# Routed expert weights read from the float32 tables, and one-hot rows scaled on ScalarE

## The diff under test

The casts and their device memory copies are taken out, with GpSimd's wait for them. The indexed weight transfers read the float32 tables, and convert on the way. ScalarE scales the one-hot rows, after every second Silu of the shared stage. Wait conditions are otherwise as before.

```diff
-                def cast(n):
-                    e, i = divmod(n, 3)
-                    g.dma_start(wb_d[i][e * P:(e + 1) * P, :], (gatew, upw, downw)[i][e * P:(e + 1) * P, :]).then_inc(s_cast, 16)
-                def one_hot_tokens(t):
...
-                    g.tensor_scalar(mv4[:, :, 0, :], om, pnum1, None, ALU.mult)
-                    g.tensor_scalar(mv4[:, :, 1, :], om, float(t), None, ALU.mult)
-                    g.drain().then_inc(s_mov, 1)
-                for n in range(8):
-                    cast(n)
-                g.wait_ge(s_const, 48)
-                for t in range(NT):
-                    one_hot_tokens(t)
-                    cast(8 + t)
-                for n in range(8 + NT, 3 * NEXP):
-                    cast(n)
...
-                g.wait_ge(s_cast, 16 * 3 * NEXP)
...
                 g.indirect_dma_start(
-                    out=wset[st][n], out_offset=None, in_=wb_d[n],
+                    out=wset[st][n], out_offset=None, in_=(gatew, upw, downw)[n],
                     in_offset=bass.IndirectOffsetOnAxis(ap=widx[:, i:i + 1], axis=0),
...
+                def one_hot_tokens(t):
+                    om = ohm[t % 2].rearrange("p (k m) -> p k m", k=TOPK)
+                    mv4 = mov[t % 2].rearrange("p (k v m) -> p k v m", k=TOPK, v=2)
+                    a.wait_ge(s_oh, t + 1)
+                    if t >= 2:
+                        a.wait_ge(s_tab, t - 1)
+                    a.activation(mv4[:, :, 0, :], om, AF.Identity, bias=f32(0.0), scale=pnum1)
+                    a.activation(mv4[:, :, 1, :], om, AF.Identity, bias=f32(0.0), scale=float(t)).then_inc(s_mov, 1)
...
                         a.activation(gf[n % 2], bank(2 * (ft % 2)), AF.Silu, bias=f32(0.0),
                                      scale=f32(1.0)).then_inc(s_ssi, 1)
+                        if ft % 2 == 1 and 0 <= slot_of(u, ft) < NT:
+                            one_hot_tokens(slot_of(u, ft))
```

More of the change, by code:

```diff
@@ L94, in build_nc @@
     xt_d = nc.dram_tensor("xt_d", [NSPAN, P, 8 * 512], BF16, kind="Internal").ap()
-    wb_d = [nc.dram_tensor(n, [NEXP * P, 8 * D], BF16, kind="Internal").ap() for n in ("gate_d", "up_d", "down_d")]
     ctx = contextlib.ExitStack()
@@ L216, in build_nc @@
         s_oh, s_mov, s_tab, s_gidx = sem("one_hot"), sem("one_hot_tokens"), sem("slot_tokens"), sem("slot_rows")
-        s_cast, s_trash = sem("weights_cast"), sem("spare_rows")
+        s_trash = sem("spare_rows")
         s_sw = [sems("shared%d_w" % e, 3) for e in range(2)]
```

## The program it belongs to

```python
xn = layernorm(x)
# attention over features: a 64x64 matrix for each head
z = softmax(einsum('byq,byk->bkq', q, k) / 8)
attn = merge(einsum('byz,bvy->bvz', z, v)) @ Wo.T
# experts
topk_idx, tw = route(xn, router_w, bias)         # 4 of 16 experts
combine = (one_hot(topk_idx, E) * tw[..., None]).sum(1)
h = einsum('td,edf->etf', xn, gate_w)
u = einsum('td,edf->etf', xn, up_w)
y = einsum('etf,efd->etd', silu(h) * u, down_w)
routed = einsum('etd,te->td', y, combine)
sh = silu(xn @ sh_gate_w) * (xn @ sh_up_w) @ sh_down_w
out = x + attn + routed + sh
```

## Baseline

| | |
|---|---|
| profiled execution, its time / span of its slowest core | 3276.06 / 3274.5 us |
| spans of the 8 cores | 3213.1 to 3274.5 us |
| TensorE matmul busy | 2756.2 us (84%) |
| VectorE, ScalarE, GpSimd busy | 784.7, 617.4, 803.5 us |

### One profiled run, no edit

The page is one execution under the profiler, slowest core; times in us unless marked ns, Lnnn a source line. Parts: engine busy times, 40 slices in busy tenths (PEclk is TensorE's granted clock), DMA queues, the critical chain, the costliest instruction groups (busy, mean ns, idle before and its releaser), DMA issues.

```text
span 3274.5 us, 48855 instructions; the slowest of 8 cores (3213.1 to 3274.5 us)
## 1 busy us (share of the span) xinstructions
PE 2756.2 (84%) x18776; PEld 1788.2 (55%) x18950; DVE 784.7 (24%) x1676; ACT 617.4 (19%) x1142; POOL 803.5 (25%) x680
## 2 busy tenths in 40 slices
PE   2588759585858488299999999999999999999997
PEld 1343324232323243046777777767767777777775
DVE  2444102121111111012222222222222222222222
ACT  2532000000000000012222222222222222222221
POOL 0000000222121220003333343334333333343331
PEclk7899879897979799699999999999999999999999
DMA  8869972898989899955565554554574647445743
GB/s 189 258 154 149 120 127 71 116 148 115 141 122 130 133 136 124 124 220 140 148 149 144 153 137 92 143 149 77 145 223 73 150 75 220 79 73 79 219 74 59
DMA packets 100480, 440.25 MB, mean 134 GB/s; under 512 B 39952, under 2 KB 40208, under 8 KB 86928
## 3 DMA queue, kind: packets, MB, share of 16 engines
q0 software_dynamic: 74944, 360.60, 60.0%
q1 hardware_dynamic: 25312, 76.52, 7.5%
HBM read 825.77 MB, written 217.84 MB: 319 GB/s over the span
## 4 chain that ended last, share of the span: by engine, by line
PE 71%; issue 10%; another core or an unknown queue 7%; POOLq 3%; DMA 3%; DVE 1%; POOL 1%; ACT 1%; SPq 1%; DVEq 0%; ACTq 0%
PE pheap L616 33%; PE pheap L635 16%; PE pheap L571 9%; PE pheap L553 7%; POOLq L332 3%; DMA heap<-x 3%; PE pheap L598 2%; POOL heap L331 1%; PE pheap L423 1%; PE pheap L487 1%; PE pheap L528 1%; SPq L260 0%; ACT heap L646 0%; ACT heap L725 0%
## 5 line engine op out<-in xcount | busy, mean ns | idle before, releaser
L616 PE MATMUL pheap<-heap 128*128 128x256 bf16 x10112 | 1129.2, 274 | 35.1 <-DVE heap L842 31.2
L616 PEld LDWEIGHTS pheap<-heap 128*128 128x128 bf16 x10112 | 990.6, 98 | 177.4 <-issue 42.5
L635 PE MATMUL pheap<-heap 128*128 128x512 bf16 x2449 | 541.5, 379 | 4.2
L553 PE MATMUL pheap<-heap 128*128 128x512 bf16 x2003 | 480.6, 400 | 69.8 <-DVE heap L804 66.8
L842 DVE TENSOR_TENSOR heap<-pheap,heap 128x256 bf16<-128x256 f32 x632 | 267.7, 425 | 893.3 <-ACT heap L725 868.7
L366 POOL DMA_INDIRECT out<-heap x158 | 252.3, 1597 | 640.8 <-DMA out<-heap 500.8
L725 ACT ACTIVATE heap<-pheap 128x256 bf16<-128x256 f32 x632 | 241.9, 384 | 884.9 <-PE pheap L616 843.6
L571 PE MATMUL pheap<-heap 128*128 128x512 bf16 x1506 | 346.3, 391 | 73.9 <-DVE heap L821 71.8
L635 PEld LDWEIGHTS pheap<-heap 128*128 128x128 bf16 x2528 | 244.0, 98 | 279.7
L553 PEld LDWEIGHTS pheap<-heap 128*128 128x128 bf16 x2048 | 210.4, 103 | 334.0 <-issue 115.3
L571 PEld LDWEIGHTS pheap<-heap 128*128 128x128 bf16 x1536 | 154.1, 100 | 265.4 <-issue 93.9
(11 more groups left out here) (133 smaller groups left out, 1105.0 us busy)
## 6 DMA issues: line engine op xcount, KB each, us to landing
heap<-x SPq DMA_DIRECT2D x64, 512.0 KB, 10.2
gate_d<-gatew POOLq DMA_DIRECT2D x16, 2048.0 KB, 22.6
up_d<-upw POOLq DMA_DIRECT2D x16, 2048.0 KB, 22.2
down_d<-downw POOLq DMA_DIRECT2D x16, 2048.0 KB, 22.0
out<-heap SPq DMA_DIRECT2D x32, 512.0 KB, 14.0
xn_d<-heap SPq DMA_DIRECT2D x33, 256.0 KB, 5.7
xt_d<-heap SPq DMA_DIRECT2D x8, 1024.0 KB, 8.4
heap<-xt_d SPq DMA_DIRECT2D x8, 1024.0 KB, 17.5
```

Of the source, the lines that this page charges most:

```text
L553: mm = t.matmul(bank(b + i), wsh[h][i][:, c * FF + ft * P:c * FF + (ft + 1) * P], xs[sp % 2][:, c * 512:(c + 1) * 512], start=(c == 0), st ...
L616: mm = t.matmul(bank(ft % 2, MT, MT * i), ww[:, c * FF + ft * P:c * FF + (ft + 1) * P], xT[j % 2][:, c * MT:(c + 1) * MT], start=(c == 0), ...
L635: mm = t.matmul(bank(b + half), gp[j % 2][:, f * MT + a * P:f * MT + (a + 1) * P], wd[:, f * D + half * 512:f * D + half * 512 + 512], sta ...
```

## Measured

New time over old: 0.9525, so faster.

The changed kernel took 3121.14 us against 3278.01 us (medians), 157 us less; the ratio is 0.9525 (95% interval 0.9495 to 0.9555), or 4.75% faster. The experiments ran on another chip, where the kernel before took 3299.7 to 3324.9 us. In some executions a die shows a lower clock and a longer time, so the ratios, ranges and traces shown use executions, or the cores of a die, without that.

A forecast was written before the change was run, and what follows sets the result against it. The prediction took TensorE to be held by GpSimd's queue where the change acts. From 3274 us it took off 350 us for the shared stage and added 315 us for the routed stage: about 3240 us, range 3130 to 3380.

The forecast's parts named there:

- Shared stage: From 299 to 1489 us: removing the casts and moving one-hot rows to ScalarE was to give back 340 to 360 us.
- stalls at the start: Early shared stage: the float32 shared weights were still to fill the transfer engines until about 350 us.
- the stage without stalls: Shared stage: eight spans of up and down products need 786 us; 820 allowed with slot tables and the clock's recovery.
- the order in GpSimd's queue: Shared stage: slot-table products wait for one-hot rows that sit behind a cast of 18.10 us.
- Routed stage: After the shared stage: reloading tables of twice the bytes at expert changes was to cost together about 315 us.
- the price of a boundary: At each expert change in the routed stage: TensorE stalls about 20 us, with 2 or 3 more for the clock.
- Three tables: At each expert change: three 2.1 MB tables take about 47 us at 134 GB/s; the addition behind them ends at about 53.
- 15 equal boundaries: Routed stage: 15 expert changes at 22 us each make 330 us, less 31 that are partly there already.
- The likeliest case: Whole kernel: 350 us gained in the shared stage, about 315 lost in the routed stage, about 3240 us; faster 0.58.
- The clock's part: At each expert change in the routed stage: 2 or 3 us more for the clock.
- 15 us at the start of the stage: Start of the routed stage: 15 us more, added once to the cost of the expert changes.
- The way to a slower end: Routed stage: 60 us for three tables, or neighbouring reloads, cost 32 us or more a boundary; near 3380 us, slower 0.34.

## Afterwards

### Why the prediction was right in direction and wrong in size

**The main cause, as measured.** The gain is the shared stage: without casts it takes 791 us instead of 1190, with TensorE busy throughout, and the routed stage starts 396 us earlier on the core that had been slowest. Against that the routed stage takes 180 us longer on that core (core 2) and 263 us longer on the core that is slowest now (core 6). Every change of expert fetches 12.6 MB of float32 where it fetched 6.3 MB of bfloat16, and TensorE stops behind the addition that is queued after these fetches: 176.8 us of waits on core 2, 247.6 us on core 6. The net is 157 us.

**Shared stage: mechanism half right, gain too small.** I expected 340 to 360 us back, mainly since the slot-table products waited for one-hot rows standing behind casts in GpSimd's order; 396 us came back. The step that failed here is that I kept 10 to 30 us of stalls at the start, from the shared weights' own float32 transfers, and allowed 820 us for the stage without stalls, partly for a clock that recovers from them. After the change the transfer engines fall idle at about 312 us, TensorE waits for almost nothing, and the stage takes 791 us at a granted clock of 1.00, where the clock had been 0.85. The stalls at the start had been the casts' as well.

I also gave the order in GpSimd's queue too much weight. In the kernel before, TensorE's 195.4 us of waits for one-hot rows were about half of what came back; 138.6 us were waits behind additions to the input rows, and some 60 us the lower clock (850.9 us busy instead of 791). With the casts put back, all in a row, and the one-hot rows left on ScalarE the kernel took 3515 to 3535 us against 3300 to 3325 before, as casts and input rows then shared the transfer engines packet for packet, 26 KB against 4 KB, and TensorE waited 572 us behind additions to input rows. With the one-hot rows back on GpSimd and no casts, the ratio to the kernel before was 0.9557 against 0.9525 for the whole change, with overlapping intervals. So the wait that the profile named was real, but it was not the limit: the casts' load on the transfer engines was. GpSimd's pauses between casts seem to have left the input rows some room (in the kernel before, 4192 packets of their queue to 2108 of the casts' from 650 to 1200 us).

**Routed stage: right mechanism, cost mis-sized.** I wrote that an addition would queue behind three reloaded tables, hold its result buffer and stop TensorE at each change of expert. That is what the trace shows, and both tests bear it out: with seven result buffers and earlier gathers, waits of 176.8 us gave way to some 70 us on the same core number (2), and with half the bytes 247.6 us fell to 48.1 us on core 6. One end is open: with seven buffers and earlier gathers cores 0 to 3 took 2932 to 2966 us instead of 3058 to 3068, but the slowest core, 7, still took 3114.6 us, and no run shows what holds it. The Trainium skill, "DMA: Bandwidth & Descriptors", section "SWDGE vs HWDGE vs iDMA", says that transfers that convert or accumulate can only be issued by GpSimd and that its path has one queue; the trace agrees, in that an addition takes 5 to 6 us alone and 38 to 50 us from the first table's issue when the tables are ahead of it.

The step that failed, and most of the miss, is the price of a boundary: about 315 us were to be lost in this stage, and core 2 lost 180. Its terms:

- Three tables were to take 47 us, priced at 134 GB/s from a stretch in which casts into device memory and other transfers took part. On core 2, which the sum was made for, the addition landed 39 to 42 us after the first table's issue instead of 53; less the 5 to 6 us of an addition alone, the tables took about 34 us, an estimate. As TensorE can go on until about 33 us, most of the stall goes with it: at a boundary that does not follow directly on another, TensorE waited 7 to 10 us instead of 20.
- I counted 15 equal boundaries. Core 2 has 15, but four of them follow directly on another and cost 18 to 19 us each; all its waits for an addition are 176.8 us, where 15 times 20 is 300. Core 6 has 13, and 247.6 us, since seven of them follow directly on another, at 21 to 26 us each, and since its fetches take longer. The likeliest case left neighbours out; they were named only for the slower end.
- The clock's part, 2 or 3 us for a boundary, was right: on core 2 TensorE's busy time in the routed stage rose from 1728.7 to 1763.2 us, 34 us for 15 boundaries.
- 15 us at the start of the stage came to 7 us on core 2 (4.9 for the first down weights, 2.4 for a gather).

Together, 34 us of busy time, 146 us of waits (176.8 less the 31.2 that were there) and these 7 make 187, near the 180 us measured.

**What the sum left out.** It was made for one core. Core 2 gained 216 us, to 3058 us, 182 us below the forecast; the kernel gained 157, as core 6 became the slowest. That the time lies only 9 us below the range is luck: two errors on core 2, 46 us in the shared stage and 135 us in the routed stage, were partly hidden by a core that the sum did not look at.

**The way to a slower end.** That needed 60 us for three tables, or neighbouring reloads, at 32 us or more for a boundary. Neighbouring reloads did happen, on core 6 above all, but the second of two cost 21 to 26 us of waits there; and the longest reload, with its addition, took 50 us.

### What to carry to other kernels

When a wait is named for an engine's queue that also issues large transfers, ask which of the two is the limit, the order in the queue or the transfer engines' time: moving the small work elsewhere can let the transfers run closer together and starve another queue. A transfer that frees a buffer (an addition, a store) should not stand behind a bulk fetch in the same queue; buffers for the length of that fetch (on cores 0 to 3), or fewer bytes, are what helped here. And price a rare bulk fetch from the very kind of transfer, and for the core with its fetches closest together.

### What the hardware showed that was not expected

Two queues with work shared the transfer engines by packets and not by bytes: 2373 packets of casts to 2372 of SyncE's queue, which loads and stores rows, in 600 us, which gave 93.7% of the engines' time to the casts. The indexed, converting fetch of three tables into the core's memory wrote 6.3 MB in about 34 us on core 2 and 39 us at core 6's first boundaries, 160 to 185 GB/s by these estimates; the casts from device memory to device memory, with 93.7% of the engines' time, wrote 62.03 MB in 600 us, 103 GB/s.

Cores 6 and 7 fetched their tables at nearly the same times, each by its own start. At core 6's three boundaries that have little or no overlap with a fetch of core 7, the addition landed 38 to 41 us after the first table's issue, and at the ten others 43 to 50 us. This fits two cores that slow each other's fetches, and would be part of why these two became the slowest; no run tested it.
